# Expert gate columns beside g, a convolution from high and low parts, high parts first in the dense products, and a new order of work in a two-layer kernel on eight cores

## The edit

The 16 gate columns of the second layer's experts are placed in the weight arena behind the first 448 columns of g, for each of the 4 blocks of 128 rows; the step gate1 (12 products of 16 columns a tile) is gone, g.0 is 464 columns wide, and ScalarE copies the logits out of its bank ahead of the tanh. The convolution's weights and its input are split into high and low parts, and it runs 9 fp32r products of 512 columns a tile in place of 3 fp32 ones. In latgate, up, g and u all products with the activations' high parts come first, and the wait for the low parts stands ahead of the last 4 products. New lists order all engines. There are 63 products of ones in place of 68, of which 8 stand in the first attention (3 before); those ahead of hturn:0, up.0:0, turnf:0 and down:0 are gone. The gpsimd, scalar and tensor lists, which are new too, are left out here.

```diff
...
-GW, UW, DW = 0, Q * EI, 2 * Q * EI
+EIG = EI + NE1
+GW, UW, DW = 0, Q * EIG, Q * EIG + Q * EI
...
     "vector": """
-        soft share mixw.0 product.0 product.1 rowlow.0 product.2 mixw.1 k0:0 latw.0 v0:0 latw.1 soft0:0 k0:1 v0:1
-        sum0:0 vb0:0 soft0:1 o0:0 vb0:1 sum0:1 latw.2 x1:0 o0:1 mixw.2 x1:1 mixw.3 rowlow.1 magnitude.0 magnitude.1
-        magnitude.2 latw.3 magnitude.3 magnitude.4 hs:0 rowlow.2 gs0:0 magnitude.5 magnitude.6 magnitude.7 magnitude.8
-        magnitude.9 scales hs:1 clamp.0 gs0:1 fs:0 clamp.1 gs.0:0 clamp.2 gs.1:0 clamp.3 norm0:0 gs.0:1 fs:1 gs.1:1
-        norm1:0 quant1:0 clip1:0 norm0:1 rope:0 norm1:1 quant1:1 soft1.0:0 clip1:1 soft1.1:0 vb1:0 sum1:0 rope:1 o1:0
-        quant2:0 vb1:1 clip2:0 soft1.0:1 soft1.1:1 x3:0 sum1:1 zs:0 o1:1 quant2:1 clip2:1 x3:1 choose:0 silu.0:0 zs:1
-        choose:1 silu.1:0 silu.0:1 es.0:0 silu.1:1 es.1:0 es.0:1 es.1:1 z:0 z:1""",
+        soft share product.0 mixw.0 product.1 rowlow.0 latw.0 mixw.1 k0:0 product.2 soft0:0 k0:1 sum0:0 v0:0 latw.1
+        v0:1 soft0:1 vb0:0 sum0:1 rowlow.1 vb0:1 latw.2 o0:0 o0:1 x1:0 x1:1 magnitude.0 rowlow.2 phase:0 magnitude.1
+        phase:1 magnitude.2 magnitude.3 mixw.2 hs:0 magnitude.4 latw.3 magnitude.5 magnitude.6 magnitude.7 magnitude.8
+        magnitude.9 gs0:0 scales mixw.3 hs:1 clamp.0 clamp.1 fs:0 gs.0:0 clamp.2 gs0:1 gs.1:0 clamp.3 norm0:0 fs:1
+        gs.0:1 gs.1:1 norm1:0 quant1:0 clip1:0 norm0:1 rope:0 norm1:1 quant1:1 soft1.0:0 clip1:1 soft1.1:0 vb1:0
+        sum1:0 rope:1 o1:0 quant2:0 clip2:0 soft1.0:1 soft1.1:1 x3:0 vb1:1 sum1:1 zs:0 o1:1 quant2:1 clip2:1 choose:0
+        silu.0:0 x3:1 silu.1:0 zs:1 es.0:0 choose:1 es.1:0 silu.0:1 silu.1:1 es.0:1 z:0 es.1:1 z:1""",
...
 SPIN_TEXT = """
-    hidden.0 6 hidden.1 2 logits 2 latw.0 3 mix0:0 1 val0:0 2 hturn:0 2 up.0:0 2 turnf:0 2 down:0 2 mix1:0 7 kv1:0 4
-    turnk:0 4 score1.0:0 5 turnx:1 6 q1:1 4 sum1:0 4 turnq:1 2 score1.0:1 2 out1:0 4 turnp1.1:1 1 u.0:0 1"""
+    hidden.0 6 hidden.1 2 logits 2 latw.0 3 mix1:0 7 kv1:0 4 turnk:0 4 score1.0:0 6 turnx:1 5 kv1:1 2 turnk:1 3
+    turno:0 4 score1.0:1 5 turnp1.1:1 1 turng.1:0 1 qk0:0 2 qk0:1 2 score0:0 1 score0:1 1 val0:0 2"""
 
...
+    xp_high, xp_low = (gs[:, k, :, :, :].rearrange("p a m n -> p (a m n)")[:, 0:NT * BT * (P + 2)]
+                       .rearrange("p (i n) -> p i n", i=NT) for k in range(2))
+    conv_high, conv_low = (hs[:, 1, k, :, :].rearrange("p q n -> p (q n)")[:, 0:SHIFTS * P]
+                           .rearrange("p (s n) -> p s n", s=SHIFTS) for k in range(2))
...
+    gate1 = [w[:, GW:GW + Q * EIG].rearrange("p (q n) -> p q n", q=Q)[:, :, HALF_EI:HALF_EI + NE1] for w in (wh, wl)]
+    gate1_in = p4[:, P4["gate1"]].rearrange("p (q e) -> p q e", q=Q)
...
-        g.memset(xp[:, 0, :], 0.0).then_inc(S["zeroed"], 1)
+        g.memset(f32(xp_low[:, :, :]), 0.0)
+        g.memset(f32(xp_high[:, :, :]), 0.0).then_inc(S["zeroed"], 1)
...
-                g.tensor_tensor(latgate[1][:, :, LAT:LG], gate0, f32(latgate[0][:, :, LAT:LG]), ALU.subtract)
-                g.tensor_tensor(gate1[1][:, :], p4[:, P4["gate1"]], f32(gate1[0][:, :]), ALU.subtract)\
+                g.tensor_tensor(conv_low[:, :, :], conv, f32(conv_high[:, :, :]), ALU.subtract)
+                g.tensor_tensor(latgate[1][:, :, LAT:LG], gate0, f32(latgate[0][:, :, LAT:LG]), ALU.subtract)\
                     .then_inc(S["gate_low"], 1)
-            elif name == "phase" and i == 0:
-
-                after(pool, S, "mixw", 0, len(MIXED) - 1)
-                g.memset(xp[:, 1, :], 0.0).then_inc(S["zeroed"], 1)
+            elif name == "gates1":
+                pool.wait_ge(S["gate_high"], 2)
+                g.tensor_tensor(gate1[1], gate1_in, f32(gate1[0]), ALU.subtract).then_inc(S["gate_low"], 1)
             elif name == "hp":
                 after(pool, S, "x1", i)
 
...
-                copy(latgate[0][:, :, LAT:LG], gate0)
+                copy(conv_high[:, :, :], conv)
+                copy(latgate[0][:, :, LAT:LG], gate0).then_inc(S["gate_high"], 1)
+            elif name == "gates1":
+
+                after(act, S, "up", NT - 1, 1)
                 act.wait_ge(S["p4_in"], 16)
-                copy(gate1[0][:, :], p4[:, P4["gate1"]]).then_inc(S["gate_high"], 1)
+                copy(gate1[0], gate1_in).then_inc(S["gate_high"], 1)
             elif name in ("wide0", "wide1"):
...
-                copy(xp[:, i, :].rearrange("p (b j) -> p b j", b=BT)[:, :, 1:1 + P],
+                copy(xp_high[:, i, :].rearrange("p (b j) -> p b j", b=BT)[:, :, 1:1 + P],
                      bank("phase", i).rearrange("p (b j) -> p b j", b=BT)).then_inc(S["xp"], 1)
...
                 after(act, S, "g", i, n)
+                if n == 0:
+                    copy(logit(i), bank("g", i, n)[:, HALF_EI:HALF_EI + NE1]).then_inc(S["logit"], 1)
...
+            elif name == "phase":
+                after(dve, S, "xp", i)
+                v.tensor_tensor(xp_low[:, i, :].rearrange("p (b j) -> p b j", b=BT)[:, :, 1:1 + P],
+                                bank("phase", i).rearrange("p (b j) -> p b j", b=BT),
+                                f32(xp_high[:, i, :]).rearrange("p (b j) -> p b j", b=BT)[:, :, 1:1 + P], ALU.subtract)\
+                    .then_inc(S["xp_low"], 1)
...
-                after(dve, S, "gate1", i)
-                v.tensor_copy(logit(i), bank("gate1", i)[:, 0:NE1]).then_inc(S["logit"], 1)
...
+            if before[0] == "g" and before[2] == 0:
+                after(pe, S, "logit", before[1])
...
+        def high_first(name, i, n, width, made, weights):
+
+            dst = bank(name, i, n)[:, 0:width]
+            after(pe, S, made + "_high", i)
+            for q in range(Q):
+                high, low = weights(q)
+                mm(dst, hs[:, i, 0, q, :], high, start=(q == 0), stop=False)
+                mm(dst, hs[:, i, 0, q, :], low, start=False, stop=False)
+            after(pe, S, made + "_low", i)
+            for q in range(Q):
+                last = mm(dst, hs[:, i, 1, q, :], weights(q)[0], start=False, stop=(q == Q - 1))
             last.then_inc(S[name], 1)
 
...
                 after(pe, S, "xp", i)
-                src = xp[:, i, :].rearrange("p (b j) -> p b j", b=BT)
+                pe.wait_ge(S["gate_low"], 1)
+                dst = bank(name, i).rearrange("p (b j) -> p b j", b=BT)
+                high, low = (w[:, i, :].rearrange("p (b j) -> p b j", b=BT) for w in (xp_high, xp_low))
                 for s in range(SHIFTS):
-                    last = mm(bank(name, i).rearrange("p (b j) -> p b j", b=BT), conv[:, s, :], src[:, :, s:s + P],
-                              start=(s == 0), stop=(s == SHIFTS - 1))
+                    mm(dst, conv_high[:, s, :], high[:, :, s:s + P], start=(s == 0), stop=False)
+                    mm(dst, conv_low[:, s, :], high[:, :, s:s + P], start=False, stop=False)
+                after(pe, S, "xp_low", i)
+                for s in range(SHIFTS):
+                    last = mm(dst, conv_high[:, s, :], low[:, :, s:s + P], start=False, stop=(s == SHIFTS - 1))
...
-                after(pe, S, "hs_low", i)
-                for q in range(Q):
-                    last = split3(pe, bank(name, i)[:, 0:LG], (hs[:, i, 0, q, :], hs[:, i, 1, q, :]),
-                                  (latgate[0][:, q, :], latgate[1][:, q, :]), q == 0, q == Q - 1)
-                last.then_inc(S["latgate"], 1)
+                high_first(name, i, n, LG, "hs", lambda q: [w[:, q, :] for w in latgate])
             elif name == "up":
-                after(pe, S, "hs_low", i)
                 if i == 0 and n == 0:
                     lows(pe, 4)
-                for q in range(Q):
-                    w = slice(UP + q * INT + n * 512, UP + q * INT + (n + 1) * 512)
-                    last = split3(pe, bank(name, i, n), (hs[:, i, 0, q, :], hs[:, i, 1, q, :]), (wh[:, w], wl[:, w]),
-                                  q == 0, q == Q - 1)
-                last.then_inc(S["up"], 1)
+                high_first(name, i, n, 512, "hs", lambda q: [w[:, UP + q * INT + n * 512:UP + q * INT + (n + 1) * 512]
+                                                             for w in (wh, wl)])
             elif name == "turnf":
                 after(pe, S, "f", i)
...
-            elif name == "gate1":
-                after(pe, S, "zs_low", i)
-                for q in range(Q):
-                    w = slice(q * NE1, (q + 1) * NE1)
-                    last = split3(pe, bank(name, i)[:, 0:NE1], (hs[:, i, 0, q, :], hs[:, i, 1, q, :]),
-                                  (gate1[0][:, w], gate1[1][:, w]), q == 0, q == Q - 1)
-                last.then_inc(S["gate1"], 1)
             elif name in ("g", "u"):
-                first = GW if name == "g" else UW
-                after(pe, S, "zs_low", i)
                 if i == 0 and n == 0:
                     lows(pe, 13 if name == "g" else 17)
-                for q in range(Q):
```

(63 more changed lines are left out.)

2 lines of the change are left out of this document (1 added, 1 removed), and 2 rows, old and new, of the table READ_BY.

## What the kernel has to compute

```python
# x (64, 32, 512); conditioned mixing, attention, conv, expert FFN; twice
x = x + attn0(cond0(x, c))                     # attn0: 8 heads of width 8, 32 tokens a batch element
h = conv1d(x, weight, groups=4, pad=4) + ctx   # 9 taps along the 512 features, (32 x 8 x 9) weights
shared = relu(h @ up_w) ** 2 @ down_w                                  # 512 -> 1024 -> 512
routed = (h @ fc1_w @ expert_w) * sum(top2(h @ gate_w)) @ fc2_w        # 8 gate logits
x = x + layernorm(shared + routed)
x = x + attn1(cond1(x, c))                     # layernorm, 8-bit activations, ternary weights, rope, softmax
z = cond2(x, c)
logits = z @ gate_w.T                          # 512 -> 16 experts
w = top2 of softmax(logits), normalized, 0 elsewhere
h = silu(z @ g.T) * (z @ u.T)                  # 16 experts x 56 columns = 896
x = x + einsum(h, d, w)                        # 896 -> 512
```

## Where the time went without the edit

| | |
|---|---|
| time, median of 3 runs | 151.13 us (151.03 to 151.39) |
| profiled execution, its own time | 151.84 us |
| span of its slowest core | 150.1 us (the others 146.6 to 148.9) |
| granted TensorE clock, that core | 0.966 of full speed |
| TensorE products | 141.9 us busy, 94% of the span, 823 instructions |
| VectorE / ScalarE / GpSimd | 90.9 / 73.3 / 63.9 us |
| products of ones | 68, 23.7 us busy |
| chain that ended last | TensorE 76%, VectorE 10%, DMA 5%, issue 2%, ScalarE 2%, GpSimd 2% |

### Its profile

The page is one execution under the profiler, slowest core; times in us unless marked ns, Lnnn a source line. Parts: engine busy times, 40 slices in busy tenths (PEclk is TensorE's granted clock), DMA queues, the critical chain, the costliest instruction groups (busy, mean ns, idle before and its releaser), DMA issues.

```text
span 150.1 us, 2289 instructions; the slowest of 8 cores (146.6 to 150.1 us)
## 1 busy us (share of the span) xinstructions
PE 141.9 (94%) x823; PEld 109.1 (73%) x823; DVE 90.9 (61%) x200; ACT 73.3 (49%) x159; POOL 63.9 (43%) x70
## 2 busy tenths in 40 slices
PE   6989999999986999999999899999999999999991
PEld 5657878763655888788686486877787889998880
DVE  1032736679998366875957999979634480746031
ACT  4430133494819699694434268784866250321100
POOL 7000000259685969542922946300387650095000
PEclk9955599999999999999999999999999999999999
DMA  4799999934645444610260251230037200000011
GB/s 116 198 266 306 329 339 314 328 149 142 144 138 144 140 140 127 180 64 0 50 197 0 84 165 36 86 140 4 0 47 235 70 4 0 0 0 0 4 70 70
DMA packets 6843, 18.10 MB, mean 121 GB/s; under 512 B 560, under 2 KB 1200, under 8 KB 6832
## 3 DMA queue, kind: packets, MB, share of 16 engines
q1 hardware_dynamic: 6832, 17.96, 39.2%
HBM read 17.43 MB, written 0.52 MB: 120 GB/s over the span
## 4 chain that ended last, share of the span: by engine, by line
PE 76%; DVE 10%; DMA 5%; issue 2%; ACT 2%; POOL 2%; SPq 1%; ACTq 0%; DVEq 0%
PE psum L177 13%; PE psum L179 12%; PE psum L178 12%; PE psum L898 7%; DMA arena<-in_expert 5%; PE psum L956 5%; PE psum L946 3%; PE psum L1106 3%; PE psum L983 3%; DVE weight_sum L674 2%; POOL w_low L382 2%; PE psum L967 1%; PE psum L1121 1%; DVE bias_rows L669 1%; PE psum L974 1%
## 5 line engine op out<-in xcount | busy, mean ns | idle before, releaser
L382 POOL TENSOR_TENSOR w_low<-stage,w_high 128x512 fp32r<-128x512 f32 (+2 forms) x42 | 51.8, 1256 | 52.1 <-ACT w_high L415 52.1
L415 ACT ACTIVATE w_high<-stage 128x512 fp32r<-128x512 f32 (+2 forms) x42 | 23.8, 593 | 4.3 <-DMA stage<-in_g 4.0
L898 PE MATMUL psum<-ones 128*128 128x512 f32 x68 | 23.7, 461 | 1.4 <-POOL ones L359 1.4
L177 PE MATMUL psum<-w_high,h_split 128*128 128x448 f32 (+2 forms) x56 | 21.1, 377 | 0.6 <-DVE h_split L736 0.4
L179 PE MATMUL psum<-w_high,h_split 128*128 128x448 f32 (+2 forms) x56 | 20.3, 363 | 0.0
L178 PE MATMUL psum<-w_low,h_split 128*128 128x448 f32 (+2 forms) x56 | 20.3, 362 | 0.0
L415 ACT ACTIVATE arena<-psum 128x512 f32<-128x512 f32 (+3 forms) x22 | 11.4, 521 | 13.3 <-PE psum L967 4.2
L898 PEld LDWEIGHTS psum<-ones 128*128 128x128 f32 x68 | 12.5, 204 | 4.0 <-POOL ones L359 1.4
L177 PEld LDWEIGHTS psum<-w_high,h_split 128*128 128x128 f32 x56 | 10.5, 188 | 3.3 <-issue 2.2
L177 PE MATMUL psum<-w_high,inner_split 128*128 128x512 f32 x30 | 11.9, 397 | 0.0
L179 PE MATMUL psum<-w_high,inner_split 128*128 128x512 f32 x30 | 11.8, 392 | 0.0
(11 more groups left out here) (200 smaller groups left out, 269.3 us busy)
## 6 DMA issues: line engine op xcount, KB each, us to landing
bit_stage<-in_bits SPq DMA_DIRECT2D x1, 2560.0 KB, 21.2
stage<-in_up SPq DMA_DIRECT2D x4, 512.0 KB, 13.1
stage<-in_down SPq DMA_DIRECT2D x4, 512.0 KB, 3.6
stage<-in_g SPq DMA_DIRECT2D x4, 448.0 KB, 3.3
stage<-in_u SPq DMA_DIRECT2D x4, 448.0 KB, 3.7
stage<-in_d SPq DMA_DIRECT2D x3, 512.0 KB, 3.8
tables<-in_pack SPq DMA_DIRECT2D x1, 706.0 KB, 11.3
tables<-in_pack SPq DMA_DIRECT2D x1, 566.0 KB, 22.0
```

The costliest lines, as they stand in the source:

```text
L177: pe.matmul(out, lhs[0], rhs[0], start=start, stop=False)
L382: g.tensor_tensor(low, src, f32(high), ALU.subtract).then_inc(w_low, 1)
L415: copy = lambda dst, src, **k: a.activation(dst, src, ACT.Copy, **k)
L898: mm(bank(name, i, n), ones[:, 0:P], ones[:, :], start=True, stop=True)
```

## Timing with the edit

Run time went down by 2.5%.

The changed kernel takes 147.21 us (median; 146.91 to 148.12), the kernel before on the same chip 151.08 us (150.95 to 151.39). The ratio is 0.975 (95% interval 0.971 to 0.980). Some executions of some kernels are slower, since one or more cores are granted a lower clock for a long stretch (in the worst of the experiments about 0.81 from 57 us on, and 9 us more); the ratios and their intervals leave these executions out.

The account below looks back on a forecast made before the run. The prediction took TensorE to bound the kernel where most of the change acts, with VectorE fuller from 33 to 47 us. It summed 151.1 - 1.4 - 2.4 - 1.0 - 0.7 - 0.3 + 1.2 = 146.5 us, range 144.6 to 149.0 us.

Parts of the forecast that it names:

- Main cause: Last FFN, TensorE: the gate's twelve products go, about 1.3 us a tile, less about 0.1 for wider g.0; 2.4 us saved.
- The convolution: Convolution on TensorE: 2.79 us a tile becomes nine fp32r products, 2.1 us; two tiles save 1.4 us.
- The step that was off: Convolution on TensorE: the old form was taken to cost 2.79 us a tile.
- High parts first: Products with the activations' high parts run ahead of those with low parts: 0.3 us saved.
- Ones: Five products of ones fewer, 1.2 us; eight leave the first FFN, five join the first attention; counted as 1.0 us saved.
- What is given back: GpSimd's weight stream and the second attention's latency are not shortened and turn part of the saving into waits: 1.2 us back.
- VectorE's order: Bias rows' low part now before the first hs, two mixing weights after x1:1; less new work and waits, 0.7 us saved.
- The way in which it could have been slower: Clock at half for ten more microseconds of TensorE work: about 5 us, 151.6 us; slower by over 0.3% had chance 0.06.

## Review

### Why the prediction was right, and where it was not

The forecast was 146.5 us, from 144.6 to 149.0, and faster; the changed kernel takes 147.21 us against 151.08 us, 2.5% less (interval 2.0% to 2.9%). The measured gain is 3.9 us where 4.6 were forecast. The total lies in the range, but several of its terms are off, and errors of both signs cancelled; that part is luck.

**Main cause.** TensorE is full in the last FFN (14.00 us of 14 busy between 122 and 136 us, before and after), and the change takes 24 products of 16 columns off it. From the first product of g.0:0, the first dense product there, to that of down1:0, the last, the kernel before takes 26.97 us and the changed one 24.58: 2.39 of the 3.77 us gained between the first mixing product and down1:0 on a core at full clock. With the gate's products put apart again and all else kept, the stretch takes 27.44 us, 2.86 more. The forecast had 2.4 us: from the start of the first gate product to the start of what follows (1.41 us, of which it took 1.3 for the twelve products), less 0.1 us for the wider g, twice. Such a product is dear for its size: they start 0.111 us apart, in the kernel before and in the one with the gate apart. The Trainium skill, TensorE: Matmul & The Clock Gate, section LDWEIGHTS, puts a weight load at the number of its columns over 1.2 in ns, which makes 107 ns for 128, an estimate by that page. The trace's 0.111 us agree, so a product of 16 columns costs about what its weight load costs. One of 464 columns starts 0.21 us before the next, one of 448 columns 0.20 us: the gate's columns beside g cost next to nothing.

**The convolution: right place, size too large.** The forecast was 1.4 us; with three fp32 products a tile again the changed kernel takes 0.91 us more, all of it before the sum of the ternary weights' magnitudes. The step that was off priced three fp32 products at 2.79 us, which is the length of a group in the timeline and holds the tail of its last product. From first start to next start a tile takes 2.72 us in the kernel before (33.14 to 35.86 us on core 1), and the two tiles back to back take 5.23 us, 2.62 a tile. Eighteen fp32r products take 4.33 us (forecast 4.2). That makes 0.9 us of the 1.4. The Trainium skill, FP8 and Floating Point Precision, section TensorE Precision Notes, says that true fp32 makes four passes through the array; 5.23/6 is 0.87 us against 0.24 us for one fp32r product, 3.6 times, which comes near. By that rule three fp32r products in place of one fp32 product save only the fourth pass.

**High parts first: 0.3 us forecast, 2.18 us measured.** This is the largest error. With the wait for VectorE's low parts put back ahead of the first product, TensorE stands 0.72 us longer before the first up product, 1.38 us before the second tile's, 0.58 us before the first tile's g and 0.31 us before the second's, and the stretch from the first mixing product to down1:0 grows from 115.76 to 117.94 us. The forecast's 0.3 us came without a row; in the kernel before, TensorE waits 0.43 us at its first dense product and no more than 0.14 us at g. That is true of the old order, which had other steps to run in those places. The new order puts up directly behind hturn (the transposes ahead of it) and g directly behind its operands, and lives on the early start. Order and early start belong together; neither can be priced by the waits of the old kernel.

**Ones: 1.0 us gained in the forecast, and not borne out.** The forecast took five fewer at 0.235 us each. The eight in the first attention, where three stood before, cost 1.50 us (without them a core at full clock takes 114.26 in place of 115.76 us). The four that went behind the sum of magnitudes gave nothing: the stretch from there to down:0 is 12.13 us before and 12.06 after, for GpSimd's low parts set it in both kernels, and TensorE now waits 0.81 us for them and 0.20 us for ScalarE. What the other four, ahead of the first tile's hturn and up, gave was not tried.

**What is given back: 1.2 us, right in kind.** The forecast named GpSimd's weight stream as one of the holders. It is: down:0 starts 0.10 us after the end of the low part that it needs. The chain that ended last runs from the sum of magnitudes over the scales and ScalarE's 2.10 us step ternary.0 to five low parts of GpSimd (7.97 us). With ternary.0 behind two weights, GpSimd had no gap, the low part was ready 0.34 us sooner and down:0 came 0.34 us sooner, still right behind it. So ScalarE's order is worth 0.34 us of that hold, and the rest is the length of GpSimd's work. By the single undoings the parts are 2.86 (gate), 2.18 (high first) and 0.91 us (convolution), 5.95 in all, for 3.77 us gained. So the rest, the new order with its ones, costs about 2.2 us. This last sum is by subtraction, and takes for granted that the parts add up, which was not tried.

**VectorE's order: 0.7 us forecast, its main part worth 1.2 us.** The forecast gave 0.7 us to the earlier bias rows and the later mixing weights. No run put this order back alone, but the kernel before shows what the bias rows' low part costs in its old place. On seven cores that step takes 1.58 us, on core 3 it takes 0.41 us. Cores 1 and 3 (VectorE), and TensorE's wait for the second tile's hp on core 1:

```profile
41.51 1.58 DVE L669 TENSOR_TENSOR bias_rows<-arena,bias_rows 8x256 fp32r<-8x256 f32 x1
```

```profile
41.91 0.41 DVE L669 TENSOR_TENSOR bias_rows<-arena,bias_rows 8x256 fp32r<-8x256 f32 x1
```

```profile
44.49 0.52 PE L1033 MATMUL psum<-ident,arena 128*128 128x128 f32 x3 [1.17 <-ACT arena L503]
```

On core 3 this wait is not there, and the first mixing product to the sum of magnitudes takes 31.79 us in place of 32.98. The changed kernel takes 31.81 us on core 1 and has no such wait on any core. So this wait of the old order is as large as the whole 1.17 us gained in that stretch; what the convolution, the early start and the ones taken out save there, and what the ones put into the first attention cost, about cancel.

**The way in which it could have been slower.** The forecast gave it as a fall of the clock to half for about ten microseconds, and about 5 us. In the profiled execution of the changed kernel the clock was 1.00 on all cores. Without the eight ones it fell on five of eight cores, and the time was 149.15 us though a core at full clock was 1.5 us quicker. With all ones in place it fell on one core of 48, with the gate's products apart, for 17 us; that core took 8 us longer up to down1:0, and the execution took 154.85 us. So the mechanism is there, at least as dear as forecast, and the eight ones that look like mere cost stand against it without ruling it out.

### What to carry to other kernels

A product of few columns costs TensorE its weight load; where the same left operand is multiplied by a wide matrix anyway, put the few columns beside it. Where an operand is split into high and low parts, run all products with the high part first, and judge that by the order it will run in, not by the waits of the old one. Price products by the distance of their starts, and before counting ones or waits as a gain, look for the next thing that the same step waits for: here taking out four products of ones only uncovered GpSimd's stream. And compare the cores of one execution: one step that is short on one core only shows what it costs on the others.

### What the runs showed of the hardware

- Cores of one execution of one program can differ in their clock. Without the eight products of ones TensorE was busy 11.6 to 12.5 of the 14 us from 19 to 33 us, with them 12.3 to 13.8 us, 13.1 on most cores. Without them five of eight cores fell to the lower level (1.2 GHz), between 25 and 33 us, and three did not. The Trainium skill, TensorE: Matmul & The Clock Gate, section HAM oscillation, ties the fall to idle gaps of TensorE. The trace agrees in part: the longest gap ahead of it was 0.97 to 1.64 us on the five, and 1.29 us on the one core that fell with the ones in place, where the 47 that kept the clock with the ones had at most 0.87 us. But the three that kept it without the ones had gaps of 0.91 to 1.01 us, and a gap of 1.50 us at 42 us, in the kernel that waits for the low parts, was followed by no fall to that level on any core. What tells these apart is not shown.
- GpSimd's subtraction of 128x512 elements took 1.25 us each in a group of four at 23 us (4.99 us). The five that down:0 waits for took 7.97 us, and two of them stand out, 2.29 us at 53.13 us and 1.74 us at 55.38 us, while VectorE wrote the bf16 ternary weights. In the kernel before five took 7.50 us in the same stage. The Trainium skill, GPSIMD Engine Reference, section Architecture, says that the engine shares its read and write port to SBUF with VectorE; the trace fits this, but no run took VectorE's work away. At 1.25 us each the five would take 6.3 us, an estimate, so some 1.7 us of the very step that holds down:0 are open, more than moving ternary.0 gave.
- One and the same VectorE step, the bias rows' low part of 8x256 elements, took 0.41 us on one core and 1.58 us on the seven others of the kernel before. Why is not shown.
